# Words moved behind the weights, a joined leaky sum and add, a factor in two pieces and five stores on two queues, in four graph layers

**Profile.** How to read it: one execution, slowest core, us unless ns; L and a number is a source line. 1 busy time by engine, 2 the same in 40 slices (tenths; PEclk the granted TensorE clock), 3 DMA queues, 4 the chain that set the end, 5 groups by cost and what they waited for, 6 DMA issues and landing times.

```text
span 133.7 us, 2934 instructions; the slowest of 8 cores (131.4 to 133.7 us)
## 1 busy us (share of the span) xinstructions
PE 118.2 (88%) x1053; PEld 93.8 (70%) x1053; DVE 104.3 (78%) x326; ACT 79.4 (59%) x155; POOL 51.7 (39%) x72
## 2 busy tenths in 40 slices
PE   5959989998979989989997699999999997999920
PEld 5948356435556679869997499999973444999920
DVE  0755979698798898853999839999989798799840
ACT  3046485984846678489726349820576589888300
POOL 2579257599999923600375700000620000000400
PEclk9999999999999999999999999999999999999998
DMA  3898999924899999960000000000000000000050
GB/s 103 116 240 108 123 161 159 154 40 79 165 171 137 191 195 130 238 122 5 2 5 0 0 5 0 0 0 5 0 2 0 0 0 0 5 0 7 2 145 20
DMA packets 24866, 9.48 MB, mean 71 GB/s; under 512 B 21392, under 2 KB 23568, under 8 KB 24848
## 3 DMA queue, kind: packets, MB, share of 16 engines
q1 hardware_dynamic: 23696, 7.15, 31.1%
q0 software_dynamic: 1152, 2.10, 11.1%
HBM read 5.57 MB, written 0.52 MB: 46 GB/s over the span
## 4 chain that ended last, share of the span: by engine, by line
PE 55%; DVE 17%; ACT 7%; POOL 6%; DMA 5%; issue 4%; SPq 1%; DVEq 0%; ACTq 0%
PE scores L1050 5%; DMA w_early<-in_early 5%; PE spare L837 4%; PE turned L1124 3%; PE scores L1124 3%; PE turned L1050 3%; PE spare L1050 3%; PE out_ps L1124 2%; DVE z L1486 2%; POOL val_lo L829 2%; PE out_ps L664 2%; POOL src_lo L764 2%; ACT probs L1430 2%; DVE scores L1656 2%; PE out_ps L665 1%
## 5 line engine op out<-in xcount | busy, mean ns | idle before, releaser
L732 POOL TENSOR_TENSOR rstd<-var_eps,minus_half 128x4 f32<-128x4 f32 (+2 forms) x12 | 9.8, 820 | 26.5 <-DVE minus_mean L1544 26.2
L1279 ACT ACTIVATE hn<-xs,norm_bias,rstd 128x128 f32<-128x128 f32 x20 | 8.3, 484 | 15.6 <-POOL norm_bias L739 15.5
L764 POOL TENSOR_TENSOR src_lo<-probs,src_hi 128x1024 f16<-128x1024 f32 x6 | 12.8, 2134 | 0.5
L837 PE MATMUL out_ps<-ident 128*128 128x128 f32 x76 | 11.6, 319 | 1.6 <-POOL ident L722 1.6
L1430 ACT ACTIVATE probs<-z,exp_bias 128x1024 f32<-128x1024 f32 x8 | 9.2, 1152 | 5.7 <-DVE exp_bias L1476 4.0
L837 PEld LDWEIGHTS out_ps<-ident 128*128 128x128 f32 x76 | 11.1, 233 | 1.6 <-POOL ident L722 1.6
L816 POOL TENSOR_TENSOR xs<-xs,upd 128x256 f32<-128x256 f32 x2 | 1.5, 756 | 27.1 <-ACT upd L1402 27.1
L1342 ACT ACTIVATE src_lo<-scores 128x512 f32<-128x512 f32 x12 | 7.0, 596 | 4.8 <-DVE scores L1656 4.8
L1486 DVE CUSTOM_DVE_ANT_0 z<-scores,src_lo 128x512 f32<-128x512 f32 x12 | 8.2, 688 | 1.9 <-ACT src_lo L1342 1.7
L1420 ACT ACTIVATE squares<-code,minus_half 128x1024 bf16<-128x1024 f16 x8 | 9.3, 1157 | 0.6
L1656 DVE COPY_PREDICATED scores<-code,scores 128x512 f32<-128x512 int16 x12 | 8.3, 689 | 1.6 <-PE scores L666 1.2
(11 more groups left out here) (327 smaller groups left out, 370.4 us busy)
## 6 DMA issues: line engine op xcount, KB each, us to landing
code<-in_adj POOLq DMA_DIRECT2D x8, 256.0 KB, 9.2
xs<-in_x SPq DMA_DIRECT2D x2, 256.0 KB, 3.6
w_later<-in_later SPq DMA_DIRECT2D x1, 384.0 KB, 7.7
w_early<-in_early SPq DMA_DIRECT2D x1, 256.0 KB, 7.0
out_x<-xs SPq DMA_DIRECT2D x1, 256.0 KB, 3.3
w_early<-in_early SPq DMA_DIRECT2D x1, 195.5 KB, 7.0
codeT<-code SPq DMA_TRANSPOSE x8, 3.4
out_x<-xs SPq DMA_DIRECT2D x1, 128.0 KB, 3.2
```

The costliest lines, as they stand in the source:

```text
L732: ins = nc.gpsimd.tensor_tensor(rstd[:, b:e], var_eps[:, b:e], minus_half[:, b:e], ALU.pow)
L764: nc.gpsimd.tensor_tensor(lo, probs[:, t % 2, :], hi, ALU.subtract).then_inc(crossed_lo, 1)
L837: nc.tensor.matmul(bank[:, 0:P], ident[:, :], ident[:, :], start=True, stop=True)
```

**Old kernel.**

| | before |
|---|---|
| time, median of 3 runs | 135.17 us (134.99 to 135.53) |
| the profiled execution's own time | 135.53 us |
| its span, slowest core | 133.7 us (all cores 131.4 to 133.7) |
| TensorE busy | 118.2 us (88%) |
| VectorE busy | 104.3 us (78%) |
| ScalarE busy | 79.4 us (59%) |
| GpSimd busy | 51.7 us (39%) |
| granted TensorE clock, by core | 0.977 to 1.000 of full |
| chain that ended last | PE 55%, DVE 17%, ACT 7%, POOL 6%, DMA 5%, issue 4% |

**Task.**

```python
h = relu(layernorm(x)); x = x + L0(h, adj)   # typed attention: scores by edge type, softmax, values
h = relu(layernorm(x)); x = x + L1(h, adj)   # leaky_relu(h @ B + (adj.T @ h / counts) @ W, 0.1)
h = relu(layernorm(x)); x = x + L2(h, adj)
h = relu(layernorm(x)); x = x + L3(h, adj)

def L2(h, adj):
    Wh = h @ W
    s_i, s_j = Wh @ a[:128], Wh @ a[128:]
    e = leaky_relu(s_i[:, None] + s_j[None, :], 0.2)
    return softmax(where(adj == 0, -inf, e)) @ Wh

def L3(h, adj):          # only adj == 1 selects a score here
    e = leaky_relu((h * A[0]) @ h.T, 0.2)
    return softmax(where(adj == 1, e, -9e15)) @ h
```

**Modification.**

- The two `words` operations of GpSimd move from layer 2's normalisation to behind all the weights of layer 2 and wait for the last of them.
- Tiles 4 to 7 get one `leaky` and one `x_add`, both on VectorE, where there were two of each, with one of the adds on GpSimd.
- The factor of the first 512 nodes is made in two pieces of 256, and the first block of weights in two pieces, each with its own wait in the gather. The column of `whv` is copied by VectorE and no longer by ScalarE, the first two tiles of `whv` end on VectorE, and the warm-up before the gathers shrinks from 7 to 3 steps (14 to 6 matmuls). The bank of the first gathered tiles is another one.
- The four stores become five, of which ScalarE issues the second and the fourth.

```diff
+FACTOR_PARTS = ((slice(0, N // 4), slice(N // 4, N // 2)), (slice(0, N // 2),))
-STORES = ((0, 4), (4, 6), (6, 7), (7, 8))
+STORES = ((0, 2), (2, 4), (4, 6), (6, 7), (7, 8))
+STORED_BY_ACT = ((2, 4), (6, 7))
-ACT_WH = 8
+DVE_WH = 2
...
-    return step[0] in ENDS_ON_ACT or step[0] == "wh" and step[2] < ACT_WH
+    return step[0] in ENDS_ON_ACT or step[0] == "wh" and step[2] >= DVE_WH
...
-    order += [("degree", 6, 8), ("update", 6, 8), ("leaky", 4, 6), ("leaky", 6, 8), ("x_add", 4, 6, "pool")]
-    order += [("x_add", 6, 8, "dve"), ("stats", 2) + g1, ("rstd", 2) + g1] + norm(2, *g0) + [("fill",) + t0]
+    order += [("degree", 6, 8), ("update", 6, 8), ("leaky", 4, 8)]
+    order += [("x_add", 4, 8, "dve"), ("stats", 2) + g1, ("rstd", 2) + g1] + norm(2, *g0) + [("fill",) + t0]
...
-    order += [("words", j) for j in MASKED_ON_PE] if not all_types else []
...
-    order += [("warm", 7, "spread", SPARE), ("empty",) + w0, ("empty",) + w1, ("factor", 1)]
+    order += [("raised_column",), ("warm", 3, "spread", SPARE), ("empty",) + w0, ("empty",) + w1, ("factor", 1)]
     order += [("empty",) + w2, ("empty",) + w3] + [("weigh", hf, j) for hf in range(2) for j in range(R)]
     order += [("witness", r) for r in range(WITNESSED_IN_1, R)]
+    order += [("words", j) for j in MASKED_ON_PE]
...
-            return banks[(TURNED + 1, SPARE, SCORES + 2, SCORES + 3)[t // 2]][:, o:o + D + 1]
+            return banks[(TURNED, SPARE, SCORES + 2, SCORES + 3)[t // 2]][:, o:o + D + 1]
...
                             for r in range(R):
                                 pool.wait_ge(adj_turned[r], 16)
+                            wait_weighed(pool, 1, R - 1)
                             nc.gpsimd.tensor_scalar(minus[:, j, :], codeT[:, j, :], -MASKED, MASKED, ALU.mult, ALU.add
                                                     ).then_inc(words_set, 1)
...
                             for t in range(b, e):
                                 o = (t % 4) * P
+                                if t == b or any(part.start == o for part in weigh_parts(b // 4, j)):
+                                    wait_weighed(pe, b // 4, j, o + P)
...
-                            if which:
-                                act.wait_ge(raised_done, 1)
-                                nc.scalar.activation(whv[:, :, D], raised[:, 0, :], ACT.Copy)
...
-                            nc.scalar.activation(s_j[:, hf * HALF:(hf + 1) * HALF], banks[bank_of(st)], ACT.Exp,
-                                                 scale=0.8, bias=shift[:, 0:1]).then_inc(factor_done, 1)
+                            for part in FACTOR_PARTS[hf]:
+                                nc.scalar.activation(s_j[:, hf * HALF:(hf + 1) * HALF][:, part], banks[bank_of(st)][:, part],
+                                                     ACT.Exp, scale=0.8, bias=shift[:, 0:1]).then_inc(factor_done, 1)
...
+                    for b, e in STORED_BY_ACT if not all_types else ():
...
+                        act.dma_start(out_rows[:, b:e, :], xs[:, b:e, :]).then_inc(stored, 16)
...
+                            elif kind == "wh":
+                                dve.wait_ge(filled, steps.index(st) + 1)
+                                for j in range(b, e):
+                                    ins = nc.vector.tensor_scalar(whv[:, j, 0:D], head[:, (j - b) * D:(j - b + 1) * D],
+                                                                  raised[:, 0, j:j + 1], None, ALU.mult)
...
+                        elif ev[0] == "raised_column":
+                            dve.wait_ge(raised_done, 1)
+                            nc.vector.tensor_copy(whv[:, :, D], raised[:, 0, :]).then_inc(column_set, 1)
...
-                            nc.vector.scalar_tensor_tensor(weighed(hf, j), s_j[:, hf * HALF:(hf + 1) * HALF],
-                                                           raised[:, 1, j:j + 1],
-                                                           codeT[:, j, hf * HALF:(hf + 1) * HALF], ALU.max, ALU.mult
-                                                           ).then_inc(weighed_dve, 1)
+                            for k, part in enumerate(weigh_parts(hf, j)):
+                                dve.wait_ge(factor_done, hf * len(FACTOR_PARTS[0]) + min(k + 1, len(FACTOR_PARTS[hf])))
+                                nc.vector.scalar_tensor_tensor(weighed(hf, j)[:, part],
...
```

More of the change, by code:

```diff
@@ L554, in one_pass @@
             factor_done = None if all_types else sem("factor_done")
+            column_set = None if all_types else sem("column_set")
             weighed_dve = None if all_types else sem("weighed_dve")
@@ L608, in one_pass, with weigh_parts, wait_weighed @@
             weigh_steps = [ev[1:] for ev in order if ev[0] == "weigh"]
-            def wait_weighed(engine, hf, j):
-                engine.wait_ge(weighed_dve, weigh_steps.index((hf, j)) + 1)
+            def weigh_parts(hf, j):
+                return FACTOR_PARTS[hf] if (hf, j) == (0, 0) else (slice(0, HALF),)
+            def wait_weighed(engine, hf, j, upto=HALF):
+                before_it = sum(len(weigh_parts(*st)) for st in weigh_steps[:weigh_steps.index((hf, j))])
+                engine.wait_ge(weighed_dve, before_it + 1 + sum(1 for part in weigh_parts(hf, j)[1:] if part.start < upto))
             def scales_queries(st):
@@ L704, in _ @@
                     for b, e in STORES:
+                        if (b, e) in STORED_BY_ACT and not all_types:
+                            continue
                         if all_types:
@@ L1044, in _ @@
                                 wait_emptied(pe, rows_of("wh", 2, j, j + 1))
+                                pe.wait_ge(column_set, 1)
                             if j == 0 and b == 4:
-                                pe.wait_ge(factor_done, 2)
-                            wait_weighed(pe, b // 4, j)
+                                pe.wait_ge(factor_done, len(FACTOR_PARTS[0]) + len(FACTOR_PARTS[1]))
                             for t in range(b, e):
                                 o = (t % 4) * P
+                                if t == b or any(part.start == o for part in weigh_parts(b // 4, j)):
+                                    wait_weighed(pe, b // 4, j, o + P)
                                 mm = nc.tensor.matmul(gathered(t), weighed(b // 4, j)[:, o:o + P], whv[:, j, :],
@@ L1457, in _ @@
                                                          ACT.Copy).then_inc(pT_hi_done, 1)
+                    for b, e in STORED_BY_ACT if not all_types else ():
+                        if e <= SHARED_ADDS:
+                            act.wait_ge(share_added, e // 2)
+                        else:
+                            act.wait_ge(x_added, 2 * R + e - SHARED_ADDS)
+                        act.dma_start(out_rows[:, b:e, :], xs[:, b:e, :]).then_inc(stored, 16)
             @block.vector
@@ L1595, in _ @@
                                         src_hi[:, ty, ks], ALU.add, ALU.subtract)
+                            elif kind == "wh" and all_types:
+                                dve.wait_ge(filled, steps.index(st) + 1)
+                                ins = nc.vector.tensor_copy(
+                                    whv[:, b:e, :],
+                                    head[:, 0:(e - b) * (D + 1)].rearrange("p (j d) -> p j d", d=D + 1))
+                            elif kind == "wh":
+                                dve.wait_ge(filled, steps.index(st) + 1)
+                                for j in range(b, e):
+                                    ins = nc.vector.tensor_scalar(whv[:, j, 0:D], head[:, (j - b) * D:(j - b + 1) * D],
+                                                                  raised[:, 0, j:j + 1], None, ALU.mult)
                             elif kind == "proj":
@@ L1626, in _ @@
                             nc.vector.scalar_tensor_tensor(upd[:, b:e, :], upd[:, b:e, :], 0.1, upd[:, b:e, :],
-                                                           ALU.mult, ALU.max).then_inc(pooled, 1)
+                                                           ALU.mult, ALU.max).then_inc(pooled, (e - b) // 2)
                         elif ev[0] == "x_add" and ev[3] == "dve":
@@ L1731, in _ @@
                             dve.wait_ge(raised_done, 2)
-                            dve.wait_ge(factor_done, hf + 1)
-                            nc.vector.scalar_tensor_tensor(weighed(hf, j), s_j[:, hf * HALF:(hf + 1) * HALF],
-                                                           raised[:, 1, j:j + 1],
-                                                           codeT[:, j, hf * HALF:(hf + 1) * HALF], ALU.max, ALU.mult
-                                                           ).then_inc(weighed_dve, 1)
+                            for k, part in enumerate(weigh_parts(hf, j)):
+                                dve.wait_ge(factor_done, hf * len(FACTOR_PARTS[0]) + min(k + 1, len(FACTOR_PARTS[hf])))
+                                nc.vector.scalar_tensor_tensor(weighed(hf, j)[:, part],
```

(4 more changed lines are left out.)

**After the run.** The edit saved 1.5% of the run time.

The changed kernel took 133.01 us (median of 4 runs, 132.72 to 133.21), beside 135.35 us for the kernel before (134.99 to 135.76). The ratio is 0.9848, with a 95% interval of 0.9808 to 0.9887: between 1.5 and 2.6 us faster. Some executions fall in a slower state, which the ratios leave out; it stays in the medians and moves them by at most 0.03 us.

What follows compares the result with a forecast made beforehand. From 70 us VectorE and handshakes with GpSimd, ScalarE and TensorE bound the kernel, later mostly TensorE, at the end the stores. Terms 0.2 + 0.55 + 0.15 + 0.6 = 1.5 us took 135.17 to 133.7 us, between 132.9 and 134.5.

Steps and rivals of the forecast that it cites:

- the stores: At the kernel's end: the last store waits behind a first issue of up to 1.68 us; two stores on ScalarE's queue save 0.6 us.
- The joined leaky sum and add: Tiles 4 to 7: one leaky sum in place of two, and the joined add, bring 0.2 us back.
- The words off the normalisation: Layer 2: removing the words' clash with VectorE's normalisation gives about 0.7 us, of which the PE transposes leave 0.55.
- The factor in two pieces and the gathers sooner: Layer 2: gathers begin about 0.7 us sooner, but VectorE is co-critical at their end, so worth 0.15 us.
- The rival: Layer 2: takes and statistics wait for the moved words, 2.2 us come back, about 135.6 us; chances same 0.11, slower 0.04.

**Why the prediction was right, and which step it had wrong.**

The main cause of the 2.1 to 2.3 us is two waits that went away. One is the tail behind the last add: with the four old stores put back alone the kernel took 134.52 us in place of 133.01. The other is the clash of the words with a normalisation on VectorE: with the words put back alone it took 134.27 us, and the traces show 0.75 us of it on every core. These runs were made on another occasion than the changed kernel's, so the sizes in time are loose: the stores are worth 1.5 us by the times, 0.9 us by the ratios to the kernel before, and 1.2 us beside a kernel with another part put back (133.35 us) of the same occasion; the words 1.3, 0.5 and 0.9 us.

The forecast was 133.7 us in a range of 132.9 to 134.5, from a sum of 1.5 us; the measured time lies at the fast end of it. Three of the four terms were right in mechanism. The fourth, the stores, read the wrong issue as the long one, credited the wrong part of the change and was too small. Its terms, one by one:

- **The joined leaky sum and add, 0.2 us forecast, 0.15 measured.** The last add of tiles 4 to 7 in layer 1 ended 7.61 in place of 7.77 us after the first degree operation of VectorE, which lies ahead of all that is changed. This was read from the traces alone; no run undid it.
- **The words off the normalisation, 0.55 us forecast, 0.75 measured in the traces.** The mechanism was right. VectorE's operation of 128 elements took 1.08 us beside a GpSimd operation of 1.05 us that had started just ahead of it, and takes 0.28 us without. The Trainium skill says in "SBUF — State Buffer", section "SBUF: two separate sides", that GpSimd and a VectorE operation in a mode that uses two ports, or with two inputs in SBUF, share a port pair as an exclusive lock: the one that starts first has it for the whole instruction. The two durations agree. The forecast took 0.15 us off for the transposes behind it, but they closed up (four in a row from 73.81 us, where there had been two and two with a gap), and nearly all 0.80 us came through.
- **The factor in two pieces and the gathers sooner, 0.15 us forecast, 0.16 measured in the traces.** The forecast said that the gathers would start 0.7 us sooner and that VectorE would keep all but 0.15 us of it. With this part put back, the gathers started 0.77 us later and the last add came 0.16 us later; the time (133.35 us) is too coarse to show it. The chain of waits of the kernel after runs through the weights on VectorE (`weighed_late`), which weren't in the page's chain before.
- **The stores, 0.6 us forecast, 0.9 to 1.5 measured by the runs.** This is the step that was wrong in part. It said that the last store waits for a first issue of up to 1.68 us, and that with two stores on ScalarE's queue "it starts at once: 0.6 us". The last store did start 0.07 us after the last add in place of 0.7 us. But the first issue, of 256 KB, took only 0.40 us; the 1.68 us are those of the second, of 128 KB, right behind it. And the second queue is not what the slowest core gained by: with all five stores on SyncE the last store still started 0.5 us late, and the kernel took 133.19 us, with a ratio of 0.9847 to the kernel before as against 0.9848 with ScalarE's two and 0.9912 with the four old stores. It is the first store in two pieces that brought the gain in time; what it changed is the worst tail (5.5 us with four stores, 4.4 us with five on SyncE, 4.1 us with five on two queues), while the mean tail fell only with the second queue (3.8, 3.9 and 2.8 us).
- **What the tail waits for** was not in the forecast. On the slowest cores it is the last nine packets of the last store, which start up to 2.3 us after the packets ahead of them and within 0.1 us of the end of an instruction fetch of 8 KB. With four stores put back, four of eight cores had that hole and tails of 4.6 to 5.5 us; with the changed stores five of eight had all data out in time (tails of 2.0 to 2.5 us). That the fetch holds the packets is inferred from these times, and two things speak against so simple a reading. On three slow cores with the four stores the hole began 0.4 to 1.0 us before the fetch's own record. And fetches of the same size at about 120 us took 0.31 to 0.53 us on all cores, where those at the end took up to 2.0 us, so these may be held up by the same thing as the packets. No run moved the fetch, so the cause of the hole stays open.
- **The rival, 2.2 us given back because the words now run beside the takes, did not happen.** The takes, in which VectorE adds the gathered sums to x, took 0.61 us for two, in the kernel before and beside the words, and the statistics 0.87 us for four in both. By the forecast's own numbers this rival would have come to 133.7 + 2.2 = 135.9 us, not 135.6.

Not foreseen was the clock. Cores 3, 4 and 7 of the profiled execution before ran 3 us at 1.2 GHz after TensorE had waited twice for 0.55 us, and lost 1.5 us each. The change closes both holes, and no core of the kernel after fell there. With the words put back alone one of the two holes is back (0.58 us), and no core fell either: 0 of 72 core records had a mean clock under 0.98, against 11 of 152 of the kernel before. Filling the holes of the kernel before with idle matmuls also kept the clock up, but the time went only from 135.26 to 135.01 us, with an interval from 0.2 us slower to 0.6 us faster, so this is a small part of the gain, if any. The four terms as measured sum to 0.15 + 0.75 + 0.16 + 0.9 to 1.5, or 2.0 to 2.6 us, within the measured interval of 1.5 to 2.6. That the time came out inside the range is in part luck: the term with the wrong cause missed by 0.3 to 0.9 us, and the words' by 0.2.

**What to carry to other kernels.**

Where a short VectorE operation between SBUF tiles takes as long as a GpSimd operation that runs at the same time, look at whether it lies on the chain of waits, and try the GpSimd work in another place: here that brought 0.75 us, and beside takes that read PSUM and statistics that read x in SBUF the words cost nothing. Where one issue of a store is long, look which one it is before naming the cause: here it was the one behind 256 KB, and two pieces in place of that first store brought as much time on one queue as on two. Behind the last computation, look at the packets and not only at the issues, and at the slowest core and not only at the mean. An earlier start of the next stage is worth only what the engine that feeds it allows, so read which engine has no idle time at the end of the stage.

**What the runs showed of the hardware.**

- The issue of a 256 KB store took SyncE 0.40 us on all eight cores before, and the issue of 128 KB right behind it 1.55 to 2.18 us. With the same four stores in the changed kernel the longest issue took 0.5 to 1.82 us, with five stores of at most 128 KB on SyncE 1.09 to 1.44 us (the third or the fourth), and with two of the five on ScalarE at most 0.67 us on any core of the changed kernel (1.04 us on one core of the run with the factor put back, which has the same stores).
- At the end of the kernel instruction fetches of 8 KB took one DMA engine for 0.3 to 2.1 us, and the last nine packets of the last store started as such a fetch ended: 1.56 us after the ones ahead of them on the slowest core before, 1.21 us on the slowest after, and 2.3 us at most. Which of them holds up the other, or whether a third thing holds up both, is not shown.
- TensorE's clock fell to half on 3 of 8 cores with the same instructions on all, and on none with most of the idle time of 1.1 us between 73 and 75.5 us filled. With 0.58 us of it alone, in the changed kernel with the words put back, no core fell.
